# First four steps of z by row tiles between the transposes, low halves of z's weights on VectorE, and the order of late work, in a graph layer on one core

**Profile.** The page is one execution under the profiler, slowest core; times in us unless marked ns, Lnnn a source line. Parts: engine busy times, 40 slices in busy tenths (PEclk is TensorE's granted clock), DMA queues, the critical chain, the costliest instruction groups (busy, mean ns, idle before and its releaser), DMA issues.

```text
span 458.3 us, 7575 instructions
## 1 busy us (share of the span) xinstructions
PE 412.2 (90%) x2498; PEld 350.3 (76%) x2498; DVE 340.4 (74%) x840; ACT 179.8 (39%) x315; POOL 129.7 (28%) x98
## 2 busy tenths in 40 slices
PE   2459899966999999999999999999999999989896
PEld 1347678745888877878888777999999888868564
DVE  6967999998997779951466899454665478788773
ACT  1564446150325654452357544434342131121261
POOL 5042423430025132112322212257774000062200
PEclk9999899995999999999999999999999999989999
DMA  7733651320012120111221111157652011110024
GB/s 219 239 92 110 190 158 52 95 65 23 1 47 69 48 68 26 46 47 26 65 69 46 46 46 46 25 159 195 198 166 89 0 47 46 46 47 1 0 90 136
DMA packets 19206, 36.46 MB, mean 80 GB/s; under 512 B 2593, under 2 KB 2843, under 8 KB 19054
## 3 DMA queue, kind: packets, MB, share of 16 engines
q1 hardware_dynamic: 17163, 32.43, 24.3%
q10 hardware_dynamic: 2016, 3.67, 2.7%
HBM read 33.54 MB, written 2.56 MB: 79 GB/s over the span
## 4 chain that ended last, share of the span: by engine, by line
PE 60%; DVE 27%; issue 7%; ACT 4%; DMA 0%; DVEq 0%; SPq 0%; ACTq 0%
PE ps L1132 14%; PE ps L1133 14%; PE ps L1134 14%; PE ps L1420 4%; PE ps L1233 3%; DVE junk L807 2%; PE ps L1148 2%; PE ps L1254 2%; DVE route_c L711 2%; DVE exp_a L895 2%; DVE route_p L710 2%; DVE score L876 2%; PE ps L1307 2%; DVE route_c L713 2%; DVE onehot_d L741 2%
## 5 line engine op out<-in xcount | busy, mean ns | idle before, releaser
L337 POOL TENSOR_TENSOR w_lo<-w_raw,w_hi 128x512 fp32r<-128x512 f32 x52 | 74.0, 1427 | 215.4 <-ACT w_hi L370 215.4
L1132 PE MATMUL ps<-w_hi,act_hi 128*125 128x512 f32 x240 | 98.1, 409 | 0.7 <-ACT counts L448 0.7
L1133 PE MATMUL ps<-w_lo,act_hi 128*125 128x512 f32 x240 | 95.5, 398 | 0.0
L1134 PE MATMUL ps<-w_hi,act_lo 128*125 128x512 f32 x240 | 95.3, 397 | 0.0
L370 ACT ACTIVATE w_hi<-w_raw 128x512 fp32r<-128x512 f32 x52 | 32.4, 631 | 65.1 <-PE ps L1134 63.4
L1134 PEld LDWEIGHTS ps<-w_hi,act_lo 128*125 128x125 f32 x240 | 45.0, 188 | 11.5
L1132 PEld LDWEIGHTS ps<-w_hi,act_hi 128*125 128x125 f32 x240 | 45.2, 188 | 10.8 <-issue 0.8
L1133 PEld LDWEIGHTS ps<-w_lo,act_hi 128*125 128x125 f32 x240 | 45.0, 187 | 9.7
L1132 PE MATMUL ps<-act_hi,w_hi 128*128 128x312 f32 (+1 forms) x128 | 39.7, 310 | 0.0
L1133 PE MATMUL ps<-act_lo,w_hi 128*128 128x312 f32 (+1 forms) x128 | 39.1, 306 | 0.0
L1134 PE MATMUL ps<-act_hi,w_lo 128*128 128x312 f32 (+1 forms) x128 | 39.1, 306 | 0.0
(11 more groups left out here) (193 smaller groups left out, 875.3 us busy)
## 6 DMA issues: line engine op xcount, KB each, us to landing
w_raw<-in_weights SPq DMA_DIRECT2D x80, 256.0 KB, 2.7
f_raw<-in_ffn_weights SPq DMA_DIRECT2D x18, 256.0 KB, 2.9
f_raw<-in_ffn_weights ACTq DMA_DIRECT2D x14, 256.0 KB, 3.3
x_sb<-in_x SPq DMA_DIRECT2D x5, 448.0 KB
out<-x_sb SPq DMA_DIRECT2D x9, 224.0 KB
alr<-in_a_lr SPq DMA_DIRECT2D x1, 896.0 KB
bias_sb<-in_bias SPq DMA_DIRECT2D x1, 448.0 KB
x_sb<-in_x SPq DMA_DIRECT2D x5, 52.0 KB
```

What stands on the lines that cost most here:

```text
L337: pool.tensor_tensor(w_lo[:, s, :], w_raw[:, s, :], w_hi[:, s, :].bitcast(f32), ALU.subtract).then_inc(w_ready, 1)
L1132: pe.matmul(dst, a[0], b[0], start=first, stop=False)
L1133: pe.matmul(dst, a[0], b[1], start=False, stop=False)
L1134: return pe.matmul(dst, a[1], b[0], start=False, stop=last)
```

**Timings so far.**

| | us |
|---|---|
| median of three runs | 460.83 (458.09 to 462.32) |
| the profiled execution, its own time | 460.2 |
| its span, first to last instruction | 458.3 |
| TensorE busy in the span | 412.2 (90%) |
| VectorE busy | 340.4 (74%) |
| ScalarE busy | 179.8 (39%) |
| GpSimd busy | 129.7 (28%) |

**Computes.**

```python
xn = layernorm(x)
x = x + gat(xn, W, a_l, a_r, src, dst) + linear_attention(xn, w_qkv) @ w_o
x = x + ternary_ffn(layernorm(x), weight, bias)
```

**Modification.** Ten things change; the numbers of the lines are those of the new program where the order is shown.

1. On TensorE, the first four steps of z are done tile by tile (`first_steps`): four transposed tiles, then tile 0's four steps, tile 4's transposes, tile 1's steps, the totals, tiles 2 to 4. The transposes use three pairs of banks in turn.
2. VectorE makes the low halves of units 4 to 15 (`weight_lo`), at places written between the route one-hots, the count one-hots and the tiles of `take_z`; GpSimd keeps units 0 to 3 and goes on with unit 16 when VectorE's twelve are done (`sem_inc`).
3. VectorE's order in the norms changes: roots 0 and 1 together, the bucket counts between the low halves of tiles 2 and 3.
4. `scale_of` stands ahead of the second group of count one-hots, and TensorE sums for it one step earlier.
5. `bucket_iota` is made by fifteen memsets on VectorE; GpSimd starts with `count_iota`, and clears `kv_blocks` after its first four low halves.
6. Small two-tensor operations of the norms become `tensor_scalar` with a pointer operand.
7. SyncE loads the first four weight units ahead of the last tile of x; ScalarE's high halves of these units and its absolute sums stand elsewhere.
8. Two ternary units instead of one are made in each of the first seven q rounds, and the last two in the first two output rounds; SyncE loads them in pairs behind each four stream units.
9. GpSimd adds the bias in four column pieces per tile.
10. The reciprocal is taken of the maximum itself, and the scale for quantisation uses the 127 in one operation; the output scale is worked out after quantisation of two tiles has been issued.

The diff, cut to its core:

```diff
@@ sync
             for t in range(NT):
+                if t == NT - 1:
+                    for s in range(QUAD):
+                        sp.dma_start(w_raw[:, s, :], weights[s]).then_inc(raw_in[s], 16)
...
+                    if z:
+                        sp.wait_ge(w_lo_z, q * QUAD + (s + 1 - 2 * QUAD))
+                    else:
+                        sp.wait_ge(w_ready, q * QUAD + (s + 1 - QUAD))
...
-            with sp.Fori(QA // 2, NSTREAM // QUAD // 2) as h:
+            with sp.Fori(QA, NSTREAM // QUAD) as q:
+                load_quad(q)
                 for s in range(2):
-                    load_quad(h * 2 + s)
-                    u = h * 2 + (s + 2 - QA)
+                    u = q * 2 + (s + 2 - 2 * QA)
                     sp.wait_ge(f_tern, u - 1)
@@ gpsimd
-            pool.iota(bucket_iota[:], [[1, NB], [0, ET]], base=0, channel_multiplier=0,
+            pool.iota(count_iota[:], [[1, SPART], [0, TWO]], base=0, channel_multiplier=0,
...
-            with pool.Fori(0, EARLY // QUAD) as q:
+            lo_quad(0)
+            pool.memset(kv_blocks[:], 0.0).then_inc(kv_zero, 1)
+            pool.wait_ge(w_lo_z, ZU)
+            pool.sem_inc(w_ready, ZU)
+            with pool.Fori(1 + ZU // QUAD, EARLY // QUAD) as q:
                 lo_quad(q)
...
-                pool.tensor_tensor(x_sb[:, t, :], x_sb[:, t, :], bias_sb[:], ALU.add).then_inc(biased, 1)
+                for lo in range(0, D, D // 4):
+                    sl = slice(lo, lo + D // 4)
+                    pool.tensor_tensor(x_sb[:, t, sl], x_sb[:, t, sl], bias_sb[:, sl], ALU.add).then_inc(biased, 1)
@@ scalar
-            for t in range(NT):
-                row(t)
...
+            row(0)
+            row(1)
+            split_rows(0)
+            root(2)
+            for s in range(QUAD):
+                act.wait_ge(raw_in[s], 16)
+                hi_unit(s)
+            root(3)
+            row(2)
+            split_rows(1)
...
@@ vector
-                    dve.scalar_tensor_tensor(c[:, 3:4], c[:, 2:3], c[:, 0:1], c[:, 2:3],
-                                             ALU.mult, ALU.mult).then_inc(signal, 1)
+                    dve.tensor_scalar(c[:, 3:4], c[:, 2:3], c[:, 0:1], c[:, 2:3],
+                                      ALU.mult, ALU.mult).then_inc(signal, 1)
...
+                for b in range(NB):
+                    dve.memset(bucket_iota[:, b, :], float(b)).then_inc(buckets_in, 1)
...
+            def weight_lo(n):
+
+                dve.wait_ge(w_hi_ready, n + 1)
+                dve.tensor_tensor(w_lo[:, n % QUAD, :], w_raw[:, n % QUAD, :], w_hi[:, n % QUAD, :].bitcast(f32),
+                                  ALU.subtract).then_inc(w_lo_z, 1)
...
+            route_onehots(0)
+            weight_lo(4)
+            weight_lo(5)
+            route_onehots(1)
+            weight_lo(6)
+            weight_lo(7)
+            for n in range(8, 11):
+                route_onehots(2 * n - 14)
+                route_onehots(2 * n - 13)
+                weight_lo(n)
...
-            take_z(0)
+            take_z(0, range(0, 2))
+            weight_lo(14)
+            take_z(0, range(2, 4))
+            weight_lo(15)
+            take_z(0, range(4, NT))
+            scale_of()
             for i in range(OH_A, OHSLOTS):
                 count_onehots(i)
-            scale_of()
             diagonals(0)
...
-                ternary(r)
+                if r < NPAIR - 1:
+                    ternary(2 * r)
...
+                if r < NPAIR - 1:
+                    ternary(2 * r + 1)
...
-                    for u in (2 * t, 2 * t + 1):
-                        ternary(NPAIR + u)
+                    if t < 2:
+                        ternary(2 * NPAIR - 2 + t)
...
-            dve.tensor_scalar(scales[:P, 3:4], scales[:P, 6:7], 1.0 / 127.0, None, ALU.mult).then_inc(gm, 1)
+            dve.reciprocal(scales[:P, 4:5], scales[:P, 6:7]).then_inc(gm, 1)
@@ tensor
+            def first_steps(nt):
+
+
+                if nt == 0:
+                    pe.wait_ge(w_ready, QUAD)
+                pe.wait_ge(act_ready, (1, 6, 6, 10, 10)[nt])
+                rws = slice(nt * P, (nt + 1) * P)
+                for k in range(QUAD):
+                    last = three_pass(ps[:P, nt, :], (act_hi[:, k, rws], act_lo[:, k, rws]),
+                                      (w_hi[:, k, :], w_lo[:, k, :]), k == 0, False)
+                    if nt == NT - 1:
+                        last.then_inc(w_used, 1)
+
+            for t in range(4):
                 row_transposes(t)
+            first_steps(0)
+            row_transposes(4)
+            first_steps(1)
+            pe.wait_ge(masks, 1)
...
+            for nt in range(2, NT):
+                first_steps(nt)
```

121 lines of the change are left out of this document (62 added, 59 removed).

**Estimate beforehand.** VectorE's list was taken to bound the front up to the first k matmul. From the profiled 460.2 us, 15.4 came off for the front and 4.0 for the tail, giving 440.8 us; range 434.5 to 449.

**Outcome.** The kernel now needs 2.7% less time.

The changed kernel takes 447.32 us (median of four runs, 446.82 to 449.01) against 459.79 for the kernel before: a ratio of 0.973, with a 95% interval of 0.967 to 0.979. It is faster, and the time lies in the range that was given, 6.5 us above the point and above the 435 to 444 of the forecast's main case. The profiled execution took 449.01 us (span 447.2), the longest of the four; so its span is 11.1 us shorter than the span before, while the medians differ by 12.5.

What follows compares the result with a forecast made beforehand.

Steps and rivals of the forecast that it cites:

- the forecast's main case: Whole kernel: the forecast with its own waits and bounds, 435 to 444 us; chance 0.70.
- The stretch from the routes to k: Route one-hots to first k matmul: 68.7 us instead of 73.4, plus 1.2 for new waits.
- Places: Place work on VectorE between totals and route one-hots: 8.5 us less its one hold, 7.4; routes from 37.6.
- Start of VectorE: Kernel start: VectorE's first statistics at 7.0 us instead of 8.75, between 6.5 and 7.4.
- Up to the totals: VectorE, statistics to totals: 23.2 us instead of 29.8, 3.9 of high-half waits gone; totals at 30.2.
- the rival of late totals: First z steps: all 24 matmuls of tiles 0 and 1 at half rate, 5.0 us more, 445.8; chance 0.11.
- Queues: Load queues and query stage: moved loads and six more ternary pairs, 14 us on VectorE, cost nothing.
- Tail: Around the maximum: 4.0 us off, from a 2.15 wait, 1.1 of slow transposes and 0.8 of four matmuls.
- The rival of an unchanged tail: Tail: something else, such as last numerators or a ternary, is late where the rows were; 444.8 us; chance 0.06.
- TensorE's pace: z on TensorE: ends near 88 us, including some 2 for a half-rate restart; not late before 91.7.
- the rival with half rate in every step: z steps on TensorE: a wait before each of twelve costs 3.2 us more per step, about 475; chance 0.03.

Runs made afterwards that it cites:

- the six others: Changed kernel with whole bias, GpSimd's low halves, scale moved back, first steps by unit, GpSimd's bucket iota, or units 16 to 19 on VectorE: stage of q 66.26 to 67.54 us.
- the ternaries' return: Changed kernel with part 8 undone: ternaries and their loads back at the old places; 443.61 us, ratio 0.969.
- units: Changed kernel with z's first four steps unit by unit behind all forty transposes, totals behind the second step; 446.12 us, ratio 0.973.
- bucket iota: Changed kernel with the bucket iota on GpSimd again and the count iota behind the other constants; 447.31 us, ratio 0.982.
- the last kernel: Changed kernel with ternaries and loads at the old places and low halves of units 16 to 19 on VectorE, run twice; 441.43 and 441.37 us.

**Why the prediction came out as it did.**

*The stretch from the routes to k: right.* 68.7 and 1.2 for waits make 69.9 us; it took 69.82. Nine holds went, four stayed, a low half costs 0.61, the slot wait went. The runs that undo single parts show the same prices for the slot wait, 2.03 us, and for the four holds that had been left in, 1.96. The low halves on GpSimd cost 4.5 us, more than the sum's 2.7, with eleven holds instead of nine.

*Places: right.* 7.4 forecast, 40.03 - 32.69 = 7.34 measured.

*Start of VectorE: earlier than forecast, and of little use.* Forecast 7.0, at best 6.5; measured 5.95. VectorE's conversion of the edges at 3.12 still ends at 3.86, with the count iota (1.37 to 3.76), but the fifteen memsets ran from 0.90 to 2.26, 0.09 us each, two thirds of that time beside the iota, and were not held. The Trainium skill ("SBUF — State Buffer", "Who interferes with whom") says that an instruction of VectorE with at most one SBUF input, outside the modes that take both ports, does not contend with GpSimd; for these memsets the trace agrees. The rest is a hold that the prediction's 2.7 us from L609 to the statistics still had in it: before, GpSimd cleared `kv_blocks` from 5.94 to 6.95, and L611 and L612 took 0.92 and 0.85 us beside it, 0.30 and 0.23 now that part 5 has moved the clearing. The run with the iota on GpSimd shows that, with x as late as in this profile, the 1.9 us of an earlier start reach neither the routes nor k.

*Up to the totals: the step that failed in the front.* The prediction said of 3.9 us of waits for high halves that the new order "leaves VectorE other work there, and I take them as gone". One of 1.13 us stayed, and with the earlier start 1.48 us of waits for x and 0.45 for the totals came on top. VectorE was ready for the totals at 32.24 instead of 30.2, k came 2.35 us late against the forecast, and this is all of that miss.

VectorE's list is not what sets this stretch. The landing of x and ScalarE's normalised rows set it up to 22.94, and TensorE from there on, which does not pause until the totals: VectorE's last high half hangs on tile 4's transposes, and these on tile 0's steps. In all eleven profiles with this order the wait for that high half is the time from tile 0's first matmul to tile 4's transposes less 3.14 us (3.38 and 0.24 at one end, 4.80 and 1.66 at the other; 4.26 and 1.13 here), and the wait for the totals is 0.45 to 0.47, since both engines start from the same transposes.

With tile 0's steps at the pace of tile 1's (2.85 us), by this estimate, VectorE would not have waited for the high half, and the totals would have come some 1.4 us earlier. So the rival of late totals came in part, by way of the high half: seven matmuls at the slow pace and 1.4 us, where it had 24 and 5.0. The other part of the miss is the landing of x, and it differs from execution to execution: in the ten of these profiles whose lists up to there are the changed kernel's the routes start between 38.06 and 40.38, and the changed kernel's 40.03 is near the late end.

*Queues: the other step that failed.* "I take nothing", since VectorE had room for six more pairs. It had: with the loads left out it does the same work and TensorE never waits. What was not followed is the load that each pair waits for, in VectorE's queue ahead of q's elu. The prediction looked at what the loads hold up on SyncE and not at who waits for them. VectorE stood 10.2 us for them, TensorE 2.67, and with some three microseconds at half rate behind that wait the stage took 4.45 us more in the profiled execution, and 0.2 to 1.5 in the six others. Of the weight loads ahead of the last x tile the prediction expected nothing either; VectorE waited 0.28 to 1.30 us for that tile in five of the twelve profiles with this order and in neither with the old one, but no run puts these loads back, so that they are the cause is not shown.

*Tail: right in size, with one cause too few.* 2.15 us of wait, the slow transposes and four matmuls made 4.0; up to the maximum 3.81 came, and 0.23 more in the steps behind it, for which nothing had been put down. The prediction put the gain down to the bias in quarters; the runs show that with the ternaries moved the bias lands early enough to be out of the way even in whole tiles. The rival of an unchanged tail is out.

*TensorE's pace: right.* z's end was forecast at 88 and came at 90.89, 2.4 of it because the routes came later; the wait of 1.75 us for ScalarE's copies had not been counted either, and the restart at half rate that had been counted, some 2 us, did not come. The counts started in time. TensorE's granted clock reads 1.00 in each window from 24 to 110 us; in the first of them it does so beside the seven slow starts, so that column does not show every slow stretch. From 42.54 on the matmuls' starts, 0.23 us apart, show none, so the rival with half rate in every step did not come. One fall of that kind is seen in the run with the scale moved back, 1.5 us at one place; in the prediction's words, one wait cost one fall and no more.

*Not in the sum at all:* the 1.65 us of half rate in the quantised products. From the first quantised transposes to the first eight in a row it is 5.65 to 5.68 us in seven of the fourteen profiles (both of the changed kernel, the ternaries' return, units, bucket iota and both of the last kernel) and 4.02 or 4.03 in the others, the kernel before among them. The parts of the change do not tell the runs with it from the runs without.

Put the measured terms in place of the failed ones, and the sum is 440.8 + 2.35 + 4.45 + 1.65 = 449.25, against 449.01 for the profiled execution. That the median lies in the range is owed to the room that was left above the point for late totals; most of the miss in the profiled execution came from the stage of q and the quantised products, for which nothing had been put down.

**What to carry to other kernels.**

When an operation is moved to an engine with room, ask first what it waits for: a wait for a transfer at the head of an in-order queue holds up everything behind it, and a share of 27 in 48 us busy says nothing about that. When a stretch is bounded by several engines in turn, taking time from one of them is worth only as much as the next arrival allows: price it from the rows that say when the inputs land, and from what stands ahead of them in the list of the engine that makes them. When two edits could each explain a gain, run each by itself; here either of two was enough.

**What was not expected of the hardware.**

Waits of TensorE of the same length had different ends. In the run without ternary loads and in the one with the scale moved back it stood 2.31 us for ScalarE's copies:

```profile
61.43 0.46 PE L1179 MATMUL ps<-w_hi,act_hi 128*125 128x512 f32 x1 [2.31 <-ACT tmp L451]
```
```profile
62.72 0.76 PE L1186 MATMUL ps<-w_hi,act_hi 128*125 128x512 f32 x1 [2.31 <-ACT tmp L459]
```

In the first the next matmul took 0.46 us, as at full rate, and the route sums started 3.54 us behind it. In the second it took 0.76, the granted clock of the windows up to 67 us was 0.63 and 0.69, for the most part the lower of the two levels, 1.2 GHz, and the route sums started 5.08 us behind it. Where a fall came it cost 1.5 to 1.8 us (5.08 - 3.54 = 1.5 here; 4.45 - 2.67 = 1.8 in the stage of q; 1.65 in the quantised products). A sum that charges each wait with a fall, or none, is off by so much at each.
